# Turning the normalized x by block loads and VectorE instead of TensorE, in the first layer of a two-layer conditioned attention kernel

## The chip, the cores and the metric

One core of one Trainium2 chip. The metric is device microseconds of one execution. A core has TensorE (PE in the profile; its weight loads are PEld), VectorE (DVE), ScalarE (ACT), GpSimd (POOL) and SyncE (SP), which here only issues DMAs. The engines run side by side; each takes its own instructions strictly in the written order, and they wait for one another with semaphores.

## The reference

x is 32 samples of 256 tokens by 256 channels, float32, with 16 heads of 16 channels. Two layers follow one another:

```python
# first layer
xn = layer_norm(x, norm_w, norm_b)
q, k, v = xn @ q_w + q_b, xn @ k_w + k_b, (xn @ v_w + v_b) * src_mask      # split in heads
y = softmax(q k^T + mask) v                                               # per head
h = layer_norm(y, sb_norm_w, sb_norm_b) * (1 + scale) + shift             # scale, shift from cond
x = x + silu(h) @ out_w + out_b
# second layer: the same frame around linear attention
q, k = softmax(q, over a head's channels), softmax(k, over tokens)
y = q (k^T v)
```

The change touches the first layer: how xn of a sample gets its channels onto the partitions, so that it can be multiplied by the weights.

## The kernel before

The first layer is a pipeline over the samples. Each pass of a loop `for t in range(B)`, written out once per engine, is a turn, and in it several samples are worked on at different stages: in turn t TensorE makes q, k and v of sample t, the score blocks for the row maxima of samples t-1 and t-2 (`rowmax`, half a sample of units behind), the score blocks for the exponentials of samples t-3 and t-4 (`scores`), the product with the values and the turning of y of sample t-4. The order within a turn is written out by hand on each engine; there is no planner.

What happens to x of sample n before, by functions and lines:

- SP loads it into one of two tiles `xt` (`xload`, L266).
- VectorE takes its statistics (`stats`, L1004 and L1006, one half of the tokens at a time).
- GpSimd normalizes it (`xnorm`, L437 to L447): a small addition, a power, a negation, and two tensor_scalar into `xn`, tokens on the partitions. It stands in turn n-1, ahead of the splits.
- TensorE turns it with four transposes into the PSUM tile `psX` (`xturn`, L1676), in turn n behind the first `scores`.
- ScalarE rounds `psX` into `xT` (`xturned`, L681), and VectorE puts the remainder into `xT2` (`xlow`, L1104). Products are made from a high and a low part of each operand.
- TensorE makes q and k (`qk`) and v (`vals`) of it, into `psX` again. ScalarE takes q and k from there with a bias, GpSimd splits them in a high and a low part (`split`, L471 and L474), and SP copies the parts into the operand tiles of the scores (`parts`, L311 to L319); VectorE adds a bias to v (`vbias`, L1114).

Around it, in a turn: VectorE reduces eight blocks of scores to row maxima (`reduce`, L1098, called by `maxima(t, 0)` to `maxima(t, 7)`; the fourth row maximum is `maxima(t, 3)`); GpSimd's `csplit` (L483, L485) splits the finished maxima of sample t-2 and waits for the reduction of `maxima(t, 4)`; TensorE turns them (`cturn`, L1651), ScalarE copies them (L697) and SP stores them as shifts among the operands (`c_in`, L323). `vmask` (L494) masks v. y of sample t-4 comes from the values' product (L1639) through ScalarE (L703) and two turnings on TensorE (`yturn`, L1664), is divided (`divide`, L1122 and L1124) and gets statistics (`ystats`, L1130 and L1132) on VectorE, is normalized by GpSimd (`ynorm`, L456 to L464) and stored by SP (`ystore`, L327). `for_later` (L1047 to L1081) is a small piece of preparation of the second layer per turn.

y already goes the way that x gets by the change: `ynorm` writes it in blocks of 32 by 32, `ystore` stores it, the second layer's `yload` (L349) loads it back as blocks with four DMAs of 64 KB, and VectorE turns each block in place with one transpose instruction (`yt_`, L1139).

Also touched: `xbias` (L516) on GpSimd adds the first layer's output bias to x of samples 4 and up into `xo`, and SP stores that (`xstore`, L340) for the second layer; samples below `BIASED` get the bias in the second layer (`xb_`).

The order of a turn on the queues that matter: GpSimd `ynorm(t-5)`, `csplit(t-2)`, `vmask(t-1)`, `xnorm(t+1)`, `split(t, 0)`, `split(t, 1)`, `xbias(t+1)`. SP `xstore(t)`, `xload(t+2)`, `ystore(t-5)`, `parts(t, 0)`, `c_in(t-2)`, `parts(t, 1)`.

Of the kernel before, what the change touches and what calls it, by code (L numbers as in the profile page):

```python
# [14 lines left out]
B = 32  # L15
T = 256
# [26 lines left out]
BIASED = 4  # L43
# [42 lines left out]
def bass_cond_seq_kernel(nc, x, cond, mask_f, mask_i, weights, emb, cols, rows, ident_d, diag_d, fill, out):  # L86
# [3 lines left out]
    fd = nc.dram_tensor("y_second", (B, 128, 2 * D), F32, kind="Internal").ap()  # L90
    yd = nc.dram_tensor("y_normed", (B, 128, 2 * D), F32, kind="Internal").ap()

    with ExitStack() as ctx:
# [85 lines left out]
        xo = sb("xo", [128, 2, D])  # L179
# [39 lines left out]
        s_w0, s_w1 = sem("s_w0"), sem("s_w1")  # L219
        s_lw = [sem(f"s_lw{i}") for i in range(3)]  # L220
# [43 lines left out]
        def _(sp):  # L264
# [123 lines left out]
            for t in range(TURNS):  # L388
                if BIASED <= t < B:
                    xstore(t)  # L390
                if ok(t + 2):
                    sp.wait_ge(s_xn, t + 1)
                    xload(t + 2)
                if ok(t - 5):
                    ystore(t - 5)
                if t < RING:
# [5 lines left out]
                if ok(t):  # L402
                    parts(t, 1)
                if t + 1 < RING:
# [22 lines left out]
        def _(g):  # L427
# [4 lines left out]
            def xnorm(n):  # L432
# [11 lines left out]
                if n >= 1:  # L444
                    g.wait_ge(s_xtr, n)
                for k in range(2):
                    ins = g.tensor_scalar(xn[:, k, :], xt[n % 2][:, k, :], nm[:, k:k + 1], rs[:, k:k + 1],  # L447
                                          ALU.add, ALU.mult)
                ins.then_inc(s_xn, 1)

# [59 lines left out]
            def xbias(n):  # L510
                if n == BIASED:
                    g.wait_ge(s_ld[3], 16 * LOADS[3])
                else:
# [81 lines left out]
            for t in range(B):  # L595
                if ok(t - 5):
# [59 lines left out]
        def _(a):  # L656
# [20 lines left out]
            def xturned(n):  # L677
                a.wait_ge(s_xtr, n + 1)
                if n >= 1:
                    a.wait_ge(s_vm, n)  # L680
                a.activation(xT[:, :, :].bitcast(F32R), psX[:, :].rearrange("p (k t) -> p k t", k=2),  # L681
                             ACT.Identity).then_inc(s_xT, 1)
# [47 lines left out]
            def xn_(n):  # L730
# [3 lines left out]
                else:  # L734
                    a.wait_ge(s_xtr, B)
# [262 lines left out]
        def _(v):  # L998
# [107 lines left out]

            def vbias(n):
# [260 lines left out]
            for t in range(B):  # L1368
# [7 lines left out]
                if ok(t) and t not in RAMP:  # L1376
# [4 lines left out]
                if t >= 1 and ok(t + 1):  # L1381
                    stats(t + 1, 0)
# [747 lines left out]
```

## Time and profile before

| | |
|---|---|
| median of 3 runs | 880.62 us (878.69 to 880.62) |
| the profiled execution | 881.35 us |
| its span, first to last instruction | 879.6 us |
| mean granted clock of TensorE | 0.996 |
| TensorE, VectorE, ScalarE, GpSimd busy | 847.8, 781.5, 676.7, 640.8 us |

The first layer takes the first 540 us, the second the rest. A timeline row is: start us, duration us, engine, line, operation, out<-in, count of merged instructions, and in brackets the engine's idle time just before and what ended it. Where an instruction overlaps the end of the one before it, its start is earlier than that end; costs within a queue are therefore read from start to start. In a row of busy times by stretch the engines stand in the order PE, PEld, DVE, ACT, POOL, each with its count of instructions. A duration in a DMA row of SP is the time that its issue took; the landing is told apart.

### The profile page before, as it was taken

To read this page: it belongs to the slowest core of one execution; us is meant where nothing else is said; L and a number is where in the kernel's file an instruction comes from. 1 tells how busy PE (TensorE), PEld (TensorE's weight loads), DVE (VectorE), ACT (ScalarE), POOL (GpSimd) and SP (SyncE) were. 2 spreads that over 40 slices of the span, in tenths; PEclk is the share of its full clock that TensorE was granted. 3 is DMA by queue.
4 is the path that set the end of the run, shared out by engine and by line. 5 is a ranking of instruction groups with operands and counts; after the bars stand their busy time and mean duration, and the time that the engine had idled before them with its cause. 6 is when DMAs were issued, how large, how long until landed. Compare 5 with 4: busy or idle time off the path is not lost.

```text
span 879.6 us, 23654 instructions
## 1 busy us (share of the span) xinstructions
PE 847.8 (96%) x8196; PEld 695.5 (79%) x8196; DVE 781.5 (89%) x1608; ACT 676.7 (77%) x1200; POOL 640.8 (73%) x1123
## 2 busy tenths in 40 slices
PE   5899999999999999999999988999999999999996
PEld 5677777777777777787777656899999999999996
DVE  5699999999999999999998866899999999999976
ACT  2247676777777777777777795899999999999975
POOL 3375767676777767676767247888888888988875
PEclk9899999999999999999999999999999999999999
DMA  7845454535354454535353414244444444444311
GB/s 256 268 153 175 151 177 152 184 129 201 137 179 160 154 183 152 176 137 201 129 190 127 159 51 122 73 144 143 132 144 136 139 139 133 139 137 149 112 32 61
DMA packets 111127, 130.06 MB, mean 148 GB/s; under 512 B 11232, under 2 KB 70592, under 8 KB 110880
## 3 DMA queue, kind: packets, MB, share of 16 engines
q1 hardware_dynamic: 111008, 128.55, 44.4%
q8 instruction: 66, 1.08, 0.5%
q14 instruction: 53, 0.43, 0.2%
HBM read 42.68 MB, written 31.29 MB: 84 GB/s over the span
## 4 chain that ended last, share of the span: by engine, by line
PE 88%; DVE 6%; issue 3%; POOL 1%; ACT 1%; SPq 0%; DMA 0%; DVEq 0%; ACTq 0%; POOLq 0%
PE psX L1518 16%; PE psY L1639 13%; PE psT L1518 10%; PE psM L1518 9%; PE psT L1618 6%; PE psT L1597 5%; PE psY L1518 5%; PE psT L1799 4%; PE psM L1618 3%; PE psY L1664 3%; PE psY L1752 3%; PE psT L1529 3%; PE psM L1597 3%; PE psX L1676 2%; DVE sb_cm L1098 1%
## 5 line engine op out<-in xcount | busy, mean ns | idle before, releaser
L1098 DVE TENSOR_REDUCE sb_cm<-psT 128x4 f32<-128x1024 f32 x168 | 202.6, 1217 | 12.9 <-PE psT L1618 12.7
L670 ACT ACTIVATE sb_P<-psT 128x1024 f32<-128x1024 f32 x176 | 177.7, 1025 | 28.2 <-PE psT L1597 13.8
L1639 PE MATMUL psY<-sb_P,sb_Vp 128*17 128x256 f32 x2048 | 129.4, 381 | 1.8 <-DVE sb_yr L1124 1.2
L1098 DVE TENSOR_REDUCE sb_cm<-psM 128x4 f32<-128x1024 f32 x88 | 107.1, 1217 | 8.0 <-PE psM L1618 7.9
L1518 PE MATMUL psX<-sb_xT,sb_W0h 128*128 128x256 f32 x488 | 94.3, 295 | 0.0
L670 ACT ACTIVATE sb_P<-psM 128x1024 f32<-128x1024 f32 x80 | 81.9, 1024 | 12.9 <-PE psM L1597 6.8
L1639 PEld LDWEIGHTS psY<-sb_P,sb_Vp 128*17 128x17 f32 x2048 | 50.2, 97 | 47.7 <-issue 4.7
L474 POOL TENSOR_TENSOR sb_qp<-sb_qp 128x512 fp32r<-128x512 f32 x64 | 82.0, 1281 | 5.3
L1618 PE MATMUL psT<-sb_Ks,sb_Qs 64*128 64x256 f32 x672 | 74.9, 305 | 2.7 <-DVE sb_cm L1098 1.4
L1518 PEld LDWEIGHTS psX<-sb_xT,sb_W0h 128*128 128x128 f32 x488 | 72.0, 193 | 4.6 <-ACT sb_qp L689 0.2
L1597 PE MATMUL psT<-sb_Qs,sb_Ks 64*128 64x256 f32 x704 | 73.9, 294 | 1.6 <-ACT sb_P L670 1.4
L456 POOL TENSOR_SCALAR sb_ve<-sb_mv 128x2 f32<-128x2 f32 x32 | 7.3, 228 | 91.4 <-DVE sb_mv L1132 91.3
L1618 PEld LDWEIGHTS psT<-sb_Ks,sb_Qs 64*128 64x128 f32 x672 | 50.4, 186 | 27.0 <-issue 13.4
L681 ACT ACTIVATE sb_xT<-psX 128x512 fp32r<-128x512 f32 x32 | 19.1, 597 | 61.1 <-PE psX L1676 61.1
L1597 PEld LDWEIGHTS psT<-sb_Qs,sb_Ks 64*128 64x128 f32 x704 | 52.6, 185 | 17.0 <-DVE sb_cm L1098 9.5
L689 ACT ACTIVATE sb_qp<-psX,sb_bq 128x256 f32<-128x256 f32 x122 | 51.1, 472 | 13.4 <-PE psX L1518 13.4
L531 POOL TENSOR_TENSOR sb_rs<-sb_ve,sb_ph 128x2 f32<-128x2 f32 x63 | 55.0, 872 | 5.2
L1518 PE MATMUL psX<-sb_xT,sb_W0l 128*128 128x256 f32 x244 | 49.2, 283 | 0.0
L1799 PE MATMUL psT<-sb_BD,sb_v 128*128 128x136 f32 x256 | 37.9, 291 | 4.2 <-DVE sb_BD L1217 3.0
L464 POOL TENSOR_SCALAR sb_Yn<-sb_yr,sb_nm,sb_rs 128x256 f32<-128x256 f32 x64 | 39.0, 614 | 3.3
L1664 PE MATMUL psY<-sb_ident,sb_yT 128*128 128x128 f32 x256 | 38.8, 274 | 2.6 <-DVE sb_yr L1124 1.4
L575 POOL TENSOR_TENSOR sb_v<-sb_v,sb_qm 128x512 f32<-128x512 f32 x32 | 34.2, 1070 | 9.6 <-DVE sb_qm L1306 9.3
(210 smaller groups left out, 2565.0 us busy)
## 6 DMA issues: line engine op xcount, KB each, us to landing
sb_Qs<-sb_qp SPq DMA_DIRECT2D x96, 256.0 KB
sb_Ks<-sb_qp SPq DMA_DIRECT2D x96, 256.0 KB
sb_xt<-in_x SPq DMA_DIRECT2D x32, 256.0 KB, 3.1
y_normed<-sb_Yn SPq DMA_DIRECT2D x32, 256.0 KB, 2.0
sb_u<-y_normed SPq DMA_DIRECT2D x128, 64.0 KB, 2.5
out<-sb_v SPq DMA_DIRECT2D x31, 256.0 KB, 2.4
x_biased<-sb_xo SPq DMA_DIRECT2D x28, 256.0 KB, 2.8
sb_u<-x_biased SPq DMA_DIRECT2D x28, 256.0 KB, 3.0
```

The costliest lines, as they stand in the source:

```text
L464: ins = g.tensor_scalar(Yn[n % 2][:, :, :, k, :].rearrange("p a i c -> p i a c"), yr[:, k, :].rearrange("p (i a c) -> p i a c", i=2, a=4), ...
L474: g.tensor_tensor(qp[w][:, 1, :, :].bitcast(F32R), qp[w][:, 1, :, :], qp[w][:, 0, :, :], ALU.subtract)\
L531: g.tensor_tensor(rs[:, k], ve[:, k], ph[:, :], ALU.pow).then_inc(e_rs[l], 1)
L670: a.activation(P[G % 4][:, :], pairs[place["S", n, g][0]][:, :], ACT.Exp).then_inc(s_ex, 1)
L689: ins = a.activation(qp[w][:, 1, o, :], home("qk"[w], n)[:, T * o:T * o + T], ACT.Identity, bias=bq[:, 2 * w + o:2 * w + o + 1])
L1098: v.tensor_reduce(cm[n % 2][:, 4 * j:4 * j + 4], scores, AX.X, ALU.max, negate=True).then_inc(s_mx, 1)
L1518: ins = pe.matmul(dst, part(lhs[a], d, o), part(rhs[b], d, r), start=(m == 0), stop=(m == 5))
L1597: ins = pe.matmul(pair[:, c:c + 256], Ks[n % RING][p:p + 64, g, 128 * m:128 * m + 128].bitcast(F32R), Qs[n % RING][p:p + 64, g, :].bitcast ...
L1618: ins = pe.matmul(pair[:, c:c + 256], Qs[n % RING][p:p + 64, j, 128 * k:128 * k + 128].bitcast(F32R), Ks[n % RING][p:p + 64, j, :].bitcast ...
L1639: ins = pe.matmul(psY[32 * j:32 * j + 17, y0:y0 + T], Vp[n % RING][:, m, 4 * gr + j, :], Pj[:, c0:c0 + 256], start=(m == 0), stop=(m == 1))
L1664: ins = pe.transpose(psY[:, 128 * q:128 * q + 128], yT[n % 2][:, q, 128 * k:128 * k + 128], ident[:, :])
L1799: ins = pe.matmul(R[i][:, 256 * f:256 * f + 136], qe[n % 2][:, f, 128 * i:128 * i + 128], BD[:, 2 * (n % 2) + f, :], start=True, stop=True)
```

## The change

From sample 6 on (`BY_BLOCK`), the normalized x of the first layer is not turned on TensorE. `xnorm` runs one turn earlier (sample t+2 in turn t) and writes in blocks into `xs`; SP stores it to DRAM (`nstore`, ahead of `parts(t, 0)`) and loads it back as blocks into `xB` with four DMAs (`nblocks`, behind `parts(t, 1)`, waiting for the store's landing); VectorE turns the blocks into `xF` (`xturn`, in turn t for sample t+1, behind `maxima(t, 3)`); ScalarE rounds `xF` into `xT`, and `xlow` moves from VectorE to the head of GpSimd's turn. `xload` and `stats` move one turn ahead to suit. The second `yturn` of a turn moves from behind `vals` to ahead of it, and `divide(t-4, 1)` ahead of `vbias`. `xbias` moves to GpSimd's turn's beginning, begins at sample 8 instead of 4, and writes into `xn`, whose place `xo` takes; samples 4 to 7 get their bias in the second layer. The core of the diff:

```diff
+BY_BLOCK = 6
-BIASED = 4
+BIASED = 8
...
-        xo = sb("xo", [128, 2, D])
+        xo = xn
+        xs = sb("xs", [128, 4, 2, 2, 32])
+        xB, xF = (sb(n, [128, 2, T]) for n in ("xB", "xF"))
...
+            def nstore(n):
+                sp.wait_ge(s_xn, n + 1)
+                sp.dma_start(xnd[n], xs[:, :, :, :, :].rearrange("p a i k c -> p (a i k c)")).then_inc(s_nd, 16)
+            def nblocks(n):
+                sp.wait_ge(s_nd, 16 * (n - BY_BLOCK + 1))
+                if n > BY_BLOCK:
+                    sp.wait_ge(s_xf, n - BY_BLOCK)
+                by_block = xnd[n].rearrange("(b s) (a e) -> a s b e", s=32, a=4)
+                tile = xB[:, :, :].rearrange("p k t -> p (k t)").rearrange("p (b e) -> p b e", b=4)
+                for q in range(4):
+                    sp.dma_start(tile[32 * q:32 * q + 32, :, :], by_block[q]).then_inc(s_nb, 16)
...
             for t in range(TURNS):
-                if BIASED <= t < B:
-                    xstore(t)
-                if ok(t + 2):
+                if BIASED <= t + 1 < B:
+                    xstore(t + 1)
+                if ok(t + 2) and t < BY_BLOCK - 1:
                     sp.wait_ge(s_xn, t + 1)
                     xload(t + 2)
+                if ok(t + 3) and t >= BY_BLOCK - 1:
+                    sp.wait_ge(s_xn, t + 2)
+                    xload(t + 3)
                 if ok(t - 5):
                     ystore(t - 5)
...
+                if ok(t + 2) and t + 2 > BY_BLOCK:
+                    nstore(t + 2)
...
                     parts(t, 1)
+                if t + 2 == BY_BLOCK:
+                    nstore(t + 2)
+                if ok(t + 2) and t + 2 >= BY_BLOCK:
+                    nblocks(t + 2)
...
+            def xlow(n):
+                g.wait_ge(s_xT, n + 1)
+                g.wait_ge(s_vm, n)
+                g.tensor_tensor(xT2[:, :, :].bitcast(F32R), xF[:, :, :], xT[:, :, :], ALU.subtract).then_inc(s_xl, 1)
...
             def second(t):
                 if ok(t - 1):
                     rs_(t - 1, 0, e_xn)
+                if t < BIASED:
+                    xb_(t)
...
             for t in range(B):
+                if t >= BY_BLOCK:
+                    xlow(t)
+                if BIASED <= t + 1 < B:
+                    xbias(t + 1)
                 if ok(t - 5):
                     ynorm(t - 5)
                 if ok(t - 2):
                     csplit(t - 2)
                 if ok(t - 1):
                     vmask(t - 1)
-                if ok(t + 1):
+                if t + 1 < BY_BLOCK:
                     xnorm(t + 1)
+                elif ok(t + 2):
+                    xnorm(t + 2)
                 if ok(t):
                     split(t, 0)
                     split(t, 1)
-                if BIASED <= t + 1 < B:
-                    xbias(t + 1)
+                if t + 2 == BY_BLOCK:
+                    xnorm(t + 2)
...
+            def xturn(n):
+                v.wait_ge(s_nb, 64 * (n - BY_BLOCK + 1))
+                if n > BY_BLOCK:
+                    v.wait_ge(s_xl, n)
+                v.transpose(xF[:, :, :].rearrange("p i t -> p (i t)").rearrange("p (q b s) -> p b q s", q=4, b=4),
+                            xB[:, :, :].rearrange("p k t -> p (k t)").rearrange("p (b q c) -> p b q c", b=4, q=4))\
+                    .then_inc(s_xf, 1)
...
                 maxima(t, 3)
+                if t >= BY_BLOCK and ok(t + 1):
+                    xturn(t + 1)
                 if t >= 4:
                     for_later(t - 4)
                 maxima(t, 4)
-                if t >= 1 and ok(t + 1):
+                if 1 <= t < BY_BLOCK - 1:
                     stats(t + 1, 1)
+                elif t >= BY_BLOCK - 1 and ok(t + 2):
+                    stats(t + 2, 1)
...
+                if t >= BY_BLOCK:
+                    divide(t - 4, 1)
+                if t + 1 == BY_BLOCK:
+                    xturn(t + 1)
                 if ok(t):
                     vbias(t)
-                if ok(t - 4):
+                if ok(t - 4) and t < BY_BLOCK:
                     divide(t - 4, 1)
+                if t + 2 == BY_BLOCK:
+                    stats(t + 2, 0)
+                    stats(t + 2, 1)
...
                 scores(t, 0)
-                if ok(t):
+                if t < BY_BLOCK:
                     xturn(t)
...
-                if ok(t):
-                    vals(t)
-                if ok(t - 4):
+                if t >= BY_BLOCK:
+                    yturn(t - 4, 1)
+                vals(t)
+                if 4 <= t < BY_BLOCK:
                     yturn(t - 4, 1)
```

## Rows read from the trace of the kernel before

**Rows 1.** Busy time in a stretch of one turn (length, engines, clock, DMA share, GB/s).

```profile
199.35:214.50 15.15, 15.15 (x181) 11.45 (x177) 14.05 (x25) 11.25 (x17) 10.81 (x20) 1.00 0.47 163
```

**Rows 2.** Waits from 150 to 500 us, the longest: us in total, times, longest.

```profile
POOL sb_ve L456 <- DVE sb_mv L1132: 72.7, 23, 6.0
```

**Rows 3.** Timeline of TensorE around the turnings of x in two turns.

```profile
213.79 0.66 PE L1676 MATMUL psX<-sb_ident,sb_xn 128*128 128x128 f32 x4
214.38 1.92 PE L1639 MATMUL psY<-sb_P,sb_Vp 128*17 128x256 f32 x32
...
228.96 0.66 PE L1676 MATMUL psX<-sb_ident,sb_xn 128*128 128x128 f32 x4
```

**Rows 4.** Timeline of VectorE: the work for later in two turns, and vbias.

```profile
205.50 0.24 DVE L1064 COPY sb_BD<-sb_diag 128x8 f32<-128x8 f32 x2
...
220.68 0.35 DVE L1069 TENSOR_SCALAR sb_W1h<-sb_W,sb_col 128x256 fp32r<-128x256 f32 x1
...
227.72 0.69 DVE L1114 TENSOR_TENSOR sb_vb<-psX,sb_rb 128x512 f32<-128x512 f32 x1
228.33 0.25 DVE L1122 RECIPROCAL sb_rd<-psY 128x16 f32<-128x16 f32 x1
```

**Rows 5.** Timeline of GpSimd in the turn of 205.50.

```profile
204.23 0.23 POOL L456 TENSOR_SCALAR sb_ve<-sb_mv 128x2 f32<-128x2 f32 x1 [3.07 <-DVE sb_mv L1132]
...
207.10 0.22 POOL L483 TENSOR_SCALAR sb_cx<-sb_cm 128x32 fp32r<-128x32 f32 x1 [0.37 <-DVE sb_cm L1098]
...
211.13 0.62 POOL L471 TENSOR_SCALAR sb_qp<-sb_qp 128x512 fp32r<-128x512 f32 x1
```

**Rows 6.** Timeline of SP's DMA issues in that turn, from y's store on.

```profile
206.75 0.32 SPq L327 DMA_DIRECT2D y_normed<-sb_Yn  x1
207.11 0.59 SPq L314 DMA_DIRECT2D sb_Qs<-sb_zero  x1
211.77 1.29 SPq L317 DMA_DIRECT2D sb_Qs<-sb_qp  x2
213.14 0.58 SPq L319 DMA_DIRECT2D sb_Qs<-sb_qp  x1
213.76 0.56 SPq L323 DMA_DIRECT2D sb_Qs<-sb_ct  x1
214.36 1.08 SPq L311 DMA_DIRECT2D sb_Ks<-mask_parts  x2
215.49 1.22 SPq L317 DMA_DIRECT2D sb_Ks<-sb_qp  x2
216.77 0.59 SPq L319 DMA_DIRECT2D sb_Ks<-sb_qp  x1
```

**Rows 7.** L349, y's block loads: issue, landing min/median/max; two stores' median landings (page).

```profile
497.20 1.89 SPq L349 DMA_DIRECT2D sb_u<-y_normed  x4
...
DMA to landing us min/median/max: 2.0/2.5/4.1
...
y_normed<-sb_Yn SPq DMA_DIRECT2D x32, 256.0 KB, 2.0
...
x_biased<-sb_xo SPq DMA_DIRECT2D x28, 256.0 KB, 2.8
```

**Rows 8.** Groups by line, 100 to 500 us (L1139: 500 to 870): busy, mean ns.

```profile
L464 POOL TENSOR_SCALAR sb_Yn<-sb_yr,sb_nm,sb_rs 128x256 f32<-128x256 f32 x54 | 32.8, 611 | 2.8
...
L516 POOL TENSOR_TENSOR sb_xo<-sb_xt,sb_rb 128x512 f32<-128x512 f32 x25 | 32.1, 1283 | 0.0
...
L447 POOL TENSOR_SCALAR sb_xn<-sb_xt,sb_nm,sb_rs 128x256 f32<-128x256 f32 x50 | 27.2, 549 | 2.7
...
L1104 DVE TENSOR_TENSOR sb_xT<-psX,sb_xT 128x512 fp32r<-128x512 f32 x25 | 17.0, 681 | 0.0
...
L1139 DVE STREAM_TRANSPOSE sb_yF<-sb_u 128x512 f32<-128x512 f32 x32 | 22.4, 701 | 0.0
```

**Rows 9.** Busy time between the layers, columns as in rows 1.

```profile
520.00:560.00 40.00, 35.15 (x284) 28.50 (x281) 29.96 (x82) 28.18 (x58) 31.14 (x57) 1.00 0.30 82
```

More of the change, by code:

```diff
@@ L443, in xnorm @@
                 g.wait_ge(s_rs, 3 * n + 3)
-                if n >= 1:
+                if n > BY_BLOCK:
+                    g.wait_ge(s_nd, 16 * (n - BY_BLOCK))
+                elif 1 <= n < BY_BLOCK:
                     g.wait_ge(s_xtr, n)
                 for k in range(2):
-                    ins = g.tensor_scalar(xn[:, k, :], xt[n % 2][:, k, :], nm[:, k:k + 1], rs[:, k:k + 1],
-                                          ALU.add, ALU.mult)
+                    if n < BY_BLOCK:
+                        ins = g.tensor_scalar(xn[:, k, :], xt[n % 2][:, k, :], nm[:, k:k + 1], rs[:, k:k + 1],
+                                              ALU.add, ALU.mult)
+                    else:
+                        ins = g.tensor_scalar(xs[:, :, :, k, :].rearrange("p a i c -> p i a c"),
+                                              xt[n % 2][:, k, :].rearrange("p (i a c) -> p i a c", i=2, a=4),
+                                              nm[:, k:k + 1], rs[:, k:k + 1], ALU.add, ALU.mult)
                 ins.then_inc(s_xn, 1)
+            def xlow(n):
+                g.wait_ge(s_xT, n + 1)
+                g.wait_ge(s_vm, n)
+                g.tensor_tensor(xT2[:, :, :].bitcast(F32R), xF[:, :, :], xT[:, :, :], ALU.subtract).then_inc(s_xl, 1)
             def ynorm(n):
@@ L677, in xturned @@
             def xturned(n):
-                a.wait_ge(s_xtr, n + 1)
+                if n < BY_BLOCK:
+                    a.wait_ge(s_xtr, n + 1)
+                    src = psX[:, :].rearrange("p (k t) -> p k t", k=2)
+                else:
+                    a.wait_ge(s_xf, n - BY_BLOCK + 1)
+                    src = xF[:, :, :]
                 if n >= 1:
                     a.wait_ge(s_vm, n)
-                a.activation(xT[:, :, :].bitcast(F32R), psX[:, :].rearrange("p (k t) -> p k t", k=2),
-                             ACT.Identity).then_inc(s_xT, 1)
+                a.activation(xT[:, :, :].bitcast(F32R), src, ACT.Identity).then_inc(s_xT, 1)
             def qk(n, w):
@@ L734, in xn_ @@
                 else:
-                    a.wait_ge(s_xtr, B)
+                    a.wait_ge(s_xtr, BY_BLOCK)
+                    a.wait_ge(s_xs, 16 * (B - BIASED))
                 for i in range(2):
@@ L1375, in _ @@
                 maxima(t, 1)
-                if ok(t) and t not in RAMP:
+                if t < BY_BLOCK and t not in RAMP:
                     xlow(t)
@@ L1390, in _ @@
                 maxima(t, 4)
-                if t >= 1 and ok(t + 1):
+                if 1 <= t < BY_BLOCK - 1:
                     stats(t + 1, 1)
+                elif t >= BY_BLOCK - 1 and ok(t + 2):
+                    stats(t + 2, 1)
                 maxima(t, 5)
@@ L1682, in qk @@
                     pe.wait_ge(s_xl, n + 1)
+                    if n >= BY_BLOCK:
+                        pe.wait_ge(s_vb, n)
                 elif n >= 2:
```

8 lines of the change are left out of this document (added).

## The prediction

> **What bounds the kernel now.** I read the page's totals first (TensorE busiest, VectorE next), then the busy time by stretch for a turn of the first layer, the waits of that layer, and one turn on each engine's timeline. In the middle of the first layer TensorE is busy for the whole of a turn, 15.15 of 15.15 us at a granted clock of 1.00, and VectorE for 14.05 [rows 1]. A turn is the distance between two turnings of x on TensorE, 213.79 to 228.96, so 15.17 us [rows 3]. The longest wait is GpSimd's for VectorE's statistics of y, 72.7 us in 23 turns, 3.2 each [rows 2]: GpSimd has room. So TensorE sets the pace and VectorE follows 1.1 us behind it: whoever takes work from TensorE may not put a wait of more than that on VectorE.
>
> **What the change takes from TensorE.** In turns 6 to 31, 26 of them, the four transposes of x go: 213.79 to 214.38, 0.59 us each turn [rows 3], 15.3 us in all if nothing else ends later. Turning y ahead of the values' product only exchanges places.
>
> **What it gives VectorE.** xlow, 681 ns, goes to GpSimd; xturn, a transpose of the same shape as the second layer's of y, 701 ns, comes in [rows 8]. VectorE's work of 14.05 us would still let a turn be 15.17 - 0.59 = 14.58. What decides is when xturn may start.
>
> **The new path.** I follow it from one xturn to the next. Everything on it runs in the written order of its queue.
>
> 1. xturn(t+1) stands on VectorE behind the fourth reduction of turn t and ahead of the work for later and the fifth reduction. A transpose of 0.70 us lets the next instruction start after about 0.61, as vbias does, which is as long (227.72 to 228.33) [rows 4].
> 2. From the work for later (205.50 [rows 4]) by the fifth reduction, whose end releases csplit (207.10, after a wait of 0.37 us for just that), then by vmask and xnorm to the start of split (211.13) [rows 5], is 5.63 us. xnorm now writes in blocks, as ynorm does: 611 instead of 549 ns for each half [rows 8], 0.12 more. From xturn's start to the end of xnorm(t+2): 0.61 + 5.63 + 0.12 = 6.36 us.
> 3. Then SP. nstore(t+2) waits for xnorm's end as ystore does for ynorm's: 0.03 to its start (an estimate from the close succession of the rows) and 0.36 to the next issue. Then come parts and c_in, all ahead of nblocks(t+2): zeros 0.63 (0.59 and a gap), Q's high parts 1.37, Q's low 0.62, the shifts 0.60, the masks 1.13, K's high 1.28, K's low 0.64 (0.59 and a gap) [rows 6]. The sum is 6.66 us. None of these issues waits for its data. split's first output is there 0.62 us after xnorm [rows 5], its last 3.8 us after (two such operations and two like xbias, 1.28 [rows 8]); SP comes to Q's high parts after 1.02 us and to K's low part after 6.0. The store has landed by then too (2.0 us for y's [rows 7]).
> 4. nblocks issues four DMAs; a pack of four takes 1.89 us, so the fourth starts 1.46 after the first. From issue to landing the same pattern took 2.0 us at least, 2.5 in the median, 4.1 at most [rows 7]; I take the median. Then xturn(t+2) may start: 6.66 + 1.46 + 2.5 = 10.62 us after xnorm.
>
> This is a ring. xturn(t+1) holds VectorE's queue, so the fifth reduction, so GpSimd's csplit and xnorm(t+2), so the store and the block loads, so xturn(t+2). Once round is 6.36 + 10.62 = 16.98 us, and it is one turn. That is longer than TensorE's 14.58 and than the 15.17 of before, so it sets the turn: **17.0 us, 1.81 more than now**. In before's own times: xnorm ends at 211.25 and the blocks land at 221.87, while VectorE is past its fourth reduction at 220.68 [rows 4], and 0.59 earlier with TensorE's gain. It waits 1.8 us in the first such turn, and then 16.98 - 14.58 = 2.4 in each, or a little more.
>
> A rule of the Trainium skill bears on term 4: in DMA: Bandwidth & Descriptors, section "Anatomy of one DMA — SWDGE (gpsimd) path", a DMA costs a fixed 2.0 us or so, most of it the receipt for its last byte, and its bytes at 436 GB/s, fitted on GpSimd's path. An estimate by that page for 64 KB is 2.15 us; the sum would be 25 x 0.35 = 9 us lower by it, about 918.
>
> **What else is touched.** xlow on GpSimd costs about 1.28 us, as xbias does, which also reads two such tiles [rows 8]. It lies in GpSimd's wait of 3 us and ends 6.36 + 3.8 + 1.28 = 11.4 us after xturn's start, about when TensorE comes to qk: nothing, or (an estimate from that near tie) up to 0.3 us a turn, which the ring hides. Were the blocks in time, that cover would be gone. SP issues some 9.5 us in a turn of 17 (the 6.66 and 1.9 here, and two stores' and a load's). ScalarE reads xF instead of psX, as many elements: nothing. TensorE will stand idle 2.4 us a turn; in the stretch where it was busy 35.15 of 40 us its clock was 1.00 [rows 9], so the clock is charged with nothing. At the entry (turns 4 and 5) VectorE has one more pair of statistics and one more transpose than before, 1.8 us, against 2 x 1.1 idle, of which a part is only gaps between instructions: 0.4, bounds 0 and 1.8. In the second layer samples 4 to 7 get their xbias there, 4 x 1.28 = 5.1 us on GpSimd, which is busy 31.14 of 40 us around its beginning [rows 9] and so has about as much to spare in four turns: bounds 0 and 5.1, I take 1.0.
>
> **Sum**, against the profiled execution, 881.35 us (its span is 879.6): 25 turns with an xturn in this place (6 to 30) x 1.81 = 45.3; turn 31 keeps TensorE's gain, -0.6; entry +0.4; second layer +1.0. Together +46.1, so 927.4; I say 927, since the median of the three runs, 880.62, is 0.7 under the profiled one. That is 5% slower.
>
> Bounds: with landings of 2.0 the ring is 16.48, 25 x 1.31 - 0.6 = +32, 914 with nothing for the last two terms. A landing directly behind K's parts may cost more: x_biased, stored just there, lands after 2.8, y on a quiet queue after 2.0 [rows 7], so 3.3 for a block, a ring of 17.78, 25 x 2.61 + 0.8 = +66, 947. The issues' own spread, some 0.2 us a turn either way, widens this to 908 to 950.
>
> **Rivals.**
>
> - *The blocks are in time, and TensorE goes on setting the turn (faster).* Place: xturn's wait. It decides from the point where the blocks land within 8.2 us of xnorm's end (a turn of 14.58 less 6.36) instead of 10.62. Then 26 x 0.59 = 15.3 come off, 866 us, or up to 874 if xlow costs 0.3 a turn. For it: TensorE is full in every turn [rows 1], and VectorE's new work weighs as much as the old. Against it: 6.66 us of issues stand between xnorm and the loads in SP's queue. Chance 0.07.
> - *The wait is there, but does not feed itself.* If csplit and xnorm were not held by the reduction behind xturn, only a longer ring over two turns would be left: from the end of y's statistics by ynorm to xnorm's end (204.14 to 211.25) 7.1 us [rows 5], 10.6 to the landing, then from xturn to the end of y's statistics a turn on 13.2 (220.68 to 204.14 + 2 x 15.17 = 234.48 is 13.8; less xlow and part of the idle time, with xturn). Together 30.9 for two turns, 15.46 each, 0.3 more than now: about 888. Against it: csplit's own wait names the reduction [rows 5]. Chance 0.04.
> - *The loads come later than any bound.* The pack meets K's three transfers in the queue and lands at the maximum, 4.1 us: ring 18.58, 25 x 3.41 = +85, about 966. For it: SP issues K's last part just before the first block. Against it: the fourth block is issued 1.5 us after that. Chance 0.06, for all that lies over 950.
> - *Ring and gain cancel* (within 0.3% of before): that needs a ring of just 15.2 us. Chance 0.02.
>
> **How the numbers follow.** The forecast has 0.81, and nearly all of it lies in 908 to 950; the range leaves out about 2 in 10. A measurement of this kernel tells 0.3%, 2.6 us, from no change. Faster is the first rival, 0.07; within 0.3% 0.02; slower the rest, 0.91.
>
> **What would show it.** Right: turns of 17.0 us in the middle of the first layer; VectorE's transpose of xB with a wait of 2 us or more ahead of it in 24 or 25 turns, ended by a DMA, 50 to 60 us in all; TensorE idle 2.4 us a turn, mostly at the turning of the shifts (cturn), which needs csplit; the four block loads on SP behind K's low part, the first 6.7 us behind xnorm's end; TensorE's busy time some 15 us less. Wrong: blocks that land ahead of the fourth reduction's end; a turn near 14.6 would be the first rival, one near 15.5 the second. If the wait is there with another length, the landing is the term that is mis-sized.

## The result and the profile after

After the change the kernel takes 928.49 us (median of 10 runs, 925.83 to 933.11), before it 879.03 us (median of 10 runs beside them): 1.0562 times as long, with an interval from 1.054 to 1.0583. The prediction was 927 us, range 908 to 950. The profiled execution took 927.35 us and its span is 925.6.

Busy time by stretch, each from one turning of x on VectorE to the next, with the sum of all such stretches in the last line (columns as in [rows 1]):

```profile
231.88:248.23 16.35, 15.62 (x189) 11.40 (x189) 14.08 (x23) 12.00 (x17) 12.78 (x22) 1.00 0.53 182
248.23:265.81 17.58, 15.68 (x185) 11.44 (x177) 14.08 (x24) 12.24 (x18) 12.09 (x21) 1.00 0.52 177
...
301.36:319.22 17.86, 15.73 (x153) 12.55 (x153) 14.18 (x24) 9.70 (x14) 11.25 (x19) 0.81 0.41 143
...
sum 410.44, PE 371.52 PEld 279.93 DVE 339.19 ACT 271.04 POOL 289.76; mean PE 15.48 PEld 11.66 DVE 14.13 ACT 11.29 POOL 12.07
```

The sum is over 24 turns, 97.17 to 507.61: 17.10 us a turn, where [rows 3] have 15.17. VectorE's own work is what it was, 14.13 for 14.05 [rows 1]. So the time went into waiting, and the timelines of one turn show where. VectorE (the reductions shown are those of the third and the fourth row maximum):

```profile
231.88 0.71 DVE L1171 STREAM_TRANSPOSE sb_xF<-sb_xB 128x512 f32<-128x512 f32 x1 [0.42 <-DMA sb_xB<-x_normed]
232.52 0.31 DVE L1128 TENSOR_SCALAR sb_W1h<-sb_W,sb_col 128x256 fp32r<-128x256 f32 x1
...
243.36 1.23 DVE L1157 TENSOR_REDUCE sb_cm<-psT 128x4 f32<-128x1024 f32 x1 [0.60 <-PE psT L1699]
...
245.88 1.23 DVE L1157 TENSOR_REDUCE sb_cm<-psT 128x4 f32<-128x1024 f32 x1 [0.21 <-PE psT L1699]
248.23 0.71 DVE L1171 STREAM_TRANSPOSE sb_xF<-sb_xB 128x512 f32<-128x512 f32 x1 [1.13 <-DMA sb_xB<-x_normed]
```

GpSimd, whose csplit now waits 1.43 us for the reduction that [rows 5] have it wait 0.37 for; then xnorm (sb_xs), split, and xlow:

```profile
234.05 0.22 POOL L528 TENSOR_SCALAR sb_cx<-sb_cm 128x32 fp32r<-128x32 f32 x1 [1.43 <-DVE sb_cm L1157]
...
237.02 1.09 POOL L486 TENSOR_SCALAR sb_xs<-sb_xt,sb_nm,sb_rs 128x256 f32<-128x256 f32 x2
238.08 0.62 POOL L516 TENSOR_SCALAR sb_qp<-sb_qp 128x512 fp32r<-128x512 f32 x1
...
241.98 1.29 POOL L494 TENSOR_TENSOR sb_xT<-sb_xF,sb_xT 128x512 fp32r<-128x512 f32 x1
```

SP: the store, the seven groups of issues of [rows 6], and the block loads:

```profile
238.14 0.32 SPq L330 DMA_DIRECT2D x_normed<-sb_xs  x1
238.50 0.59 SPq L321 DMA_DIRECT2D sb_Qs<-sb_zero  x1
...
244.02 0.60 SPq L326 DMA_DIRECT2D sb_Ks<-sb_qp  x1
244.72 1.99 SPq L340 DMA_DIRECT2D sb_xB<-x_normed  x4
```

Read together they are the ring: xturn at 231.88, xnorm's end at 238.11, the store at 238.14, the loads at 244.72, the next xturn at 248.23. The chain of waits that ended last, on the page of the profile, has taken in the same members:

```profile
PE 45%; SPq 19%; POOL 11%; DVE 11%; DMA 6%; issue 6%; ACT 1%; POOLq 0%; DVEq 0%; ACTq 0%
```

TensorE has lost half of its 88% of before, and SP's queue, which computes nothing, has 19% of the chain.

### The profile page after: what moved, and what is told of

Same layout as the page of the kernel before. It is cut to its first block, busy times and chain, and to the rows that moved or that the text cites. A ratio compares the mean times of both kernels' runs of the same rounds, so it can differ in the third digit from the quotient of the medians.

```text
span 925.6 us, 23640 instructions
## 1 busy us (share of the span) xinstructions
PE 852.4 (92%) x8092; PEld 697.3 (75%) x8092; DVE 781.4 (84%) x1608; ACT 676.9 (73%) x1200; POOL 669.9 (72%) x1149
## 3 DMA queue, kind: packets, MB, share of 16 engines
q8 instruction: 65, 1.06, 0.5%
## 4 chain that ended last, share of the span: by engine, by line
PE 45%; SPq 19%; POOL 11%; DVE 11%; DMA 6%; issue 6%; ACT 1%; POOLq 0%; DVEq 0%; ACTq 0%
PE psT L1599 9%; PE psM L1599 8%; DMA sb_xB<-x_normed 6%; SPq L324 6%; DVE sb_cm L1157 5%; PE psX L1599 5%; PE psY L1599 4%; SPq L340 4%; PE psT L1882 3%; SPq L326 3%; SPq L318 3%; PE psY L1835 2%; PE psT L1610 2%; POOL sb_xs L486 2%; PE psY L1720 2%
## 5 line engine op out<-in xcount | busy, mean ns | idle before, releaser
L1599 PE MATMUL psX<-sb_xT,sb_W0h 128*128 128x256 f32 x488 | 100.5, 311 | 0.3 <-ACT sb_qp L747 0.2
L1678 PE MATMUL psT<-sb_Qs,sb_Ks 64*128 64x256 f32 x704 | 76.5, 301 | 26.1 <-DVE sb_cm L1157 24.5
L1599 PEld LDWEIGHTS psX<-sb_xT,sb_W0h 128*128 128x128 f32 x488 | 77.8, 208 | 4.9 <-ACT sb_qp L747 0.7
L1699 PE MATMUL psT<-sb_Ks,sb_Qs 64*128 64x256 f32 x672 | 77.5, 313 | 2.6 <-DVE sb_cm L1157 2.6
L528 POOL TENSOR_SCALAR sb_cx<-sb_cm 128x32 fp32r<-128x32 f32 x32 | 7.0, 218 | 87.2 <-DVE sb_cm L1157 87.2
L755 ACT ACTIVATE sb_ct<-psY 64x128 fp32r<-64x128 f32 x32 | 8.7, 271 | 68.3 <-PE psY L1732 68.3
L1599 PE MATMUL psX<-sb_xT,sb_W0l 128*128 128x256 f32 x244 | 52.2, 298 | 0.0
L1678 PE MATMUL psM<-sb_Qs,sb_Ks 64*128 64x256 f32 x320 | 35.7, 301 | 15.1 <-DVE sb_cm L1157 15.0
L1745 PE MATMUL psY<-sb_ident,sb_yT 128*128 128x128 f32 x256 | 42.4, 291 | 2.7 <-DVE sb_yr L1192 1.2
L1171 DVE STREAM_TRANSPOSE sb_xF<-sb_xB 128x512 f32<-128x512 f32 x26 | 18.5, 710 | 29.9 <-DMA sb_xB<-x_normed 29.8
```

The source lines that it names most:

```text
L1599: ins = pe.matmul(dst, part(lhs[a], d, o), part(rhs[b], d, r), start=(m == 0), stop=(m == 5))
L1678: ins = pe.matmul(pair[:, c:c + 256], Ks[n % RING][p:p + 64, g, 128 * m:128 * m + 128].bitcast(F32R), Qs[n % RING][p:p + 64, g, :].bitcast ...
L1699: ins = pe.matmul(pair[:, c:c + 256], Qs[n % RING][p:p + 64, j, 128 * k:128 * k + 128].bitcast(F32R), Ks[n % RING][p:p + 64, j, :].bitcast ...
L1745: ins = pe.transpose(psY[:, 128 * q:128 * q + 128], yT[n % 2][:, q, 128 * k:128 * k + 128], ident[:, :])
```

## Experiments

A kernel is the changed kernel with the edit shown, where no other is named. Times are medians; ratios are to the kernel before, with their intervals.

**1. xturn behind the next statistics.** This takes csplit's reduction out from behind xturn, and so breaks the ring, and leaves all the work.

```
                 maxima(t, 3)
-                if t >= BY_BLOCK and ok(t + 1):
-                    xturn(t + 1)
...
                 elif t >= BY_BLOCK - 1 and ok(t + 2):
                     stats(t + 2, 1)
+                if t >= BY_BLOCK and ok(t + 1):
+                    xturn(t + 1)
                 maxima(t, 5)
```

> The changed kernel with xturn one reduction later on VectorE: behind the fifth row maximum and the second half of the statistics of x, instead of behind the fourth. Ring theory: the wait for the blocks no longer stands ahead of the reduction that csplit waits for, nor of the statistics that xnorm waits for, so the ring is cut. Blocks issued 6.6 us behind the store land about 8.6 us into a turn of 14.6, VectorE comes there after about 9.2, so the wait goes from 30 us in all to under 5 and TensorE sets the turn again at 14.6 to 14.9: 866 to 874 us. Rival, the wait does not feed itself: it would shift by one reduction, and the time would come down by little, to 888 or more. Rival, the loads are late because of other traffic in the queue: the wait stays at 1 us or more a turn, 900 or more.

878.82 us, ratio 0.9985 [0.997, 1.0]. A turn is 14.99 us; the store follows xturn after 3.71 us where it was 6.31, and xturn's wait is gone: it begins at once at 235.50, as below. That the ring cost the time is shown. But the 15 us that TensorE was relieved of did not come out.

```profile
229.86 1.23 DVE L1157 TENSOR_REDUCE sb_cm<-psT 128x4 f32<-128x1024 f32 x1 [0.60 <-PE psT L1699]
...
232.38 1.22 DVE L1157 TENSOR_REDUCE sb_cm<-psT 128x4 f32<-128x1024 f32 x1 [0.23 <-PE psT L1699]
...
235.50 0.69 DVE L1171 STREAM_TRANSPOSE sb_xF<-sb_xB 128x512 f32<-128x512 f32 x1
```

**2. Loads ahead of K's parts.** The ring is left as it is, with 3 us less of SP's queue in it.

```
                 c_in(t - 2)
+                if ok(t + 2) and t + 2 > BY_BLOCK:
+                    nblocks(t + 2)
                 if ok(t):
                     parts(t, 1)
...
-                if ok(t + 2) and t + 2 >= BY_BLOCK:
+                if t + 2 == BY_BLOCK:
                     nblocks(t + 2)
```

> The changed kernel with xturn where it was, but SP issues the block loads ahead of the masks and K's parts, behind the shifts. Ring theory: the 3.0 us of those issues leave the ring, 17.1 - 3.0 = 14.1 us, which is under TensorE's 14.6, so xturn hardly waits and the turn is 14.6 to 15.2 (K's parts come 2 us later, and the row maxima that need them five units into the next turn have about 1 us to spare, so up to 0.6 us a turn may be lost there): 866 to 882 us. Rival, the loads are late because of traffic with K's parts: then the loads land earlier too, but the turn falls by the landing's excess of about 0.5 us only, 915. Rival, TensorE's clock after idle time is what costs: no forecast under 900.

893.79 us, 1.0163 [1.0142, 1.0185]. The loads follow the store after 3.61 us (6.77 before the edit) and xturn no longer waits. K's parts come 2 us later for that, and now TensorE waits ahead of the row maxima, which read them, in 14 turns of 24. The list of waits of this kernel (total, times, longest):

```profile
PE psT L1701 <- issue: 11.5, 9, 2.1
PE psM L1701 <- issue: 3.3, 5, 2.0
```

"issue" means that the profile names no releaser; it has no landing for these DMAs. That K's parts end these waits is read from their ends, which lie 2.6 to 3.1 us behind the issue of K's last part in nine turns, and 4.0 to 4.6 in the five longest. A mean turn is 15.71, and the 866 to 882 us that were expected were missed. What is taken out of the queue ahead of one transfer is put ahead of another.

**3. TensorE's work put back.** Four transposes a turn of a constant, whose result nothing reads, where the turning of x was.

```
                 if t < BY_BLOCK:
                     xturn(t)
+                else:
+                    pe.wait_ge(s_vb, t)
+                    for q in range(4):
+                        pe.transpose(psX[:, 128 * q:128 * q + 128], ident[:, :], ident[:, :])
```

> The changed kernel in which TensorE still does its four 128x128 transposes per turn from sample 6 on (of the identity, into the tile that q and k overwrite; nobody reads the result). Ring theory: TensorE has 2 us to spare in a turn of 17.1, so 0.59 us of work there cost nothing: 926 to 930 us, the same as the changed kernel within 0.5%; the transposes of before were then worth nothing there. Rival, TensorE still ends the turn (clock or order): 26 x 0.59 = 15 us more, 943. Rival, the time is lost to a lower clock after idle time: with less idle time the clock stays up, and the time falls by several us, under 922.

928.56 us, 1.0551 [1.053, 1.0572], the time of the changed kernel. TensorE's busy time is 9 us more (861.4 for 852.4) and its turn 17.07: TensorE has room in the ring, and giving it less to do is worth nothing there.

**4. Only the second turning of y ahead of the values' product**, with the division ahead of vbias, in the kernel before.

```
+                if t >= 6:
+                    divide(t - 4, 1)
+                vbias(t)
+                if 4 <= t < 6:
                     divide(t - 4, 1)
...
+                if t >= 6:
+                    yturn(t - 4, 1)
+                vals(t)
+                if 4 <= t < 6:
                     yturn(t - 4, 1)
```

> The kernel before with one part of the change alone: from turn 6 on the second turning of y stands ahead of the values' product of x, and its division ahead of vbias. Ring theory and prediction: an exchange of places on TensorE, nothing in the sum, 879 us within 2.6. Rival: VectorE's waits for TensorE (0.7 us a turn) get shorter and TensorE gets its score tiles earlier: up to 0.2 us x 26 = 5 us less; or vbias, now later, holds up the next turning of x into the same tile: up to 0.6 us x 26 = 15 us more.

879.12 us, 0.9992 [0.9977, 1.0006]: nothing, as the prediction had it.

**5. xturn at the end of the turn**, behind the second division of y (and no longer behind the fourth maximum).

```
                 maxima(t, 3)
-                if t >= BY_BLOCK and ok(t + 1):
-                    xturn(t + 1)
...
                     divide(t - 4, 1)
-                if t + 1 == BY_BLOCK:
+                if t + 1 >= BY_BLOCK and ok(t + 1):
                     xturn(t + 1)
```

> The changed kernel with xturn at the end of VectorE's turn, behind the second division of y and ahead of vbias (where sample 6 has it already). The first experiment cut the loads' ring, but its turn was 14.99 us and not 14.6. Second-ring theory, read from its trace: the second turning of y on TensorE, now ahead of the values' product, waits for the first division (yturn starts at 224.16, just behind it); from there to the third reduction of the next turn 5.70 us on TensorE, from there to the end of the next first division 9.25 us on VectorE with xturn's 0.61 in it: 14.95. With xturn behind that division the second ring is 14.34, under TensorE's 14.6: 867 to 871 us, about 1.2% under before. Rival, VectorE as a whole is full at 15 us: no gain from the place, 877 to 881. Rival, xT comes too late on ScalarE because xturn ends later: TensorE waits at qk, 880 or more.

887.38 us, 1.0071 [1.0048, 1.0095], a turn of 15.25. The rival's sign is in the list of waits: ScalarE now waits for the transposed x.

```profile
ACT sb_xT L740 <- DVE sb_xF L1171: 23.1, 22, 1.1
```

**6. Experiment 1 with y's second turning and division as before the change.**

```
-                if t >= BY_BLOCK:
-                    yturn(t - 4, 1)
                 vals(t)
-                if 4 <= t < BY_BLOCK:
+                if t >= 4:
                     yturn(t - 4, 1)
```

> The kernel of the first experiment (xturn behind the fifth row maximum) with the second turning of y back behind the values' product and its division back behind vbias, as before the change. Second-ring theory: the turning no longer stands in the way of the values' product while the division is late, so the ring of 14.95 us opens, and TensorE's 14.6 or VectorE's 14.4 and small waits set the turn: 868 to 875. Rival, VectorE is full: 877 to 881, as in the first experiment. Rival, the transposed order frees psX later for q and k: over 881.

878.95 us, 0.9986 [0.9969, 1.0003], a turn of 15.00. That part of the change has no share in what is missing either. TensorE's list has a wait for VectorE's division here too, now ahead of the values' product:

```profile
PE psY L1718 <- DVE sb_yr L1192: 3.9, 25, 0.2
```

**7. One block load of four** from sample 7 on; the other three quarters of xB are stale.

```
-                for q in range(4):
+                for q in range(4 if n == BY_BLOCK else 1):
...
-                v.wait_ge(s_nb, 64 * (n - BY_BLOCK + 1))
+                v.wait_ge(s_nb, 64 + 16 * (n - BY_BLOCK))
```

> The changed kernel (xturn behind the fourth row maximum) in which, from sample 7 on, only the first of the four block loads is issued; the other three quarters of xB keep sample 6, so x is turned wrongly for three quarters, and the time is all that counts. Ring theory: the fourth load starts 1.46 to 1.5 us after the first, and that leaves the ring: 17.1 - 1.5 = 15.6 us a turn, 24 turns, 36 us less: 892 us (889 to 897). Rival, the wait is for the landing of the pack as a whole, with the traffic of K's parts ahead of it in the queue: the first load is nearer to that traffic and would land as late as the fourth: 915 or more. Rival, the clock: TensorE still idles 1 us a turn, its clock falls as often, over 905.

903.77 us, 1.026 [1.0235, 1.0285]: 24.7 us less than the changed kernel and not 36. Where the load was on time, xturn stood 2.3 us behind its issue and the turn was 15.2 us: the ring's pieces, 6.3, 6.6 and 2.3, give just that, and in most of these turns the reduction ahead of xturn ends within 0.1 us of the landing, so the ring and VectorE's own queue are nearly tied there. Six samples' loads (9, 14, 17, 22, 25 and 30) came 1.6 us or more later than that, and these six are among the nine late ones of the changed kernel, of which below. The rival of the clock has a share: the granted clock is 0.90 in four turns, and in three of these, where xturn waits for nothing, the turn is 16.5 to 16.8 us.

**8. Only the bias of samples 4 to 7 in the second layer**, in the kernel before.

```
-BIASED = 4
+BIASED = 8
...
+                if t < BIASED:
+                    xb_(t)
```

> The kernel before with one part of the change alone: x of samples 4 to 7 gets its bias in the second layer (four more additions of 1.28 us on GpSimd there, four fewer in the first layer). Prediction's term: +1.0 us, bounds 0 and 5.1; so 879 to 884. Rival: GpSimd is the second layer's second bound and all of it comes through, 884 or more.

882.98 us, 1.0025 [1.0011, 1.0038]: 2.2 us more by the interval's middle, where the sum had 1.0.

Experiments 1, 5 and 6 left a question: with the store's ring cut, what holds a turn at 15.0 and not at 14.6? In experiment 1 TensorE, too, waits once a turn: its list has y's second turning behind VectorE's division.

```profile
PEld psY L1745 <- DVE sb_yr L1192: 6.5, 20, 0.3
```

VectorE waits for TensorE's third and fourth row maximum (0.60 and 0.23 above), TensorE for VectorE's division: a second ring, through both engines, with xturn on VectorE's stretch between them. In one turn of experiment 1 TensorE takes 5.70 us from y's turning behind the division (224.16) to the third row maximum (229.86), and VectorE from there to the next such turning (239.11) 9.25, with xturn in it. The last four kernels test it.

**9. xturn directly behind the first division**, out of that stretch.

```
                     divide(t - 4, 0)
+                if t >= BY_BLOCK and ok(t + 1):
+                    xturn(t + 1)
                 maxima(t, 7)
```

> The turning of x(t+1) stands directly behind the first division of y, ahead of the eighth maximum; y's second turning stays ahead of the values' product as in the change. Theory, two rings: with the turning there the store's ring has over 3 us of room, and the ring from the third reduction over the first division of y and TensorE's part behind it to the third row maximum holds 8.6 us of VectorE and 5.7 us of TensorE, 14.3 us; the other, over the second division, about 14.5 us. A turn is then set by TensorE's own work, 14.6 us, and the time is 867 to 873 us. Rival: transposed x now comes too late on ScalarE, or VectorE has no such room (as with the turning at the end of the turn, 887 us): a turn of 15.0 us or more and 877 us or more.

884.55 us, 1.0051 [1.0033, 1.0069], a turn of 15.25: worse, and the rival's time, but xT late on ScalarE, which it named, is not in the list. The wait for the division is gone from TensorE's list; in its place the row maxima wait for the reductions that free their PSUM tiles.

```profile
PEld psT L1699 <- DVE sb_cm L1157: 11.0, 28, 0.6
```

**10. Experiment 9 with two samples fewer in the second layer.**

```
-BIASED = 8
+BIASED = 6
```

> As the kernel with the turning behind the first division, and only samples 0 to 5 get their bias in the second layer (BIASED = 6): samples 6 and 7 have it added in the first layer, by one addition of GpSimd and one store each. The eight in the second layer instead of four cost 2.2 us when tried alone, so two fewer give back about 1.1 us: 1 us below the kernel of the same call with eight. Rival: the two stores more, on SP's queue in turns 5 and 6 where the loads of the blocks begin, take this back: no difference.

883.42 us, 1.0033 [1.0015, 1.0051]: 1.1 us less than experiment 9 by the medians, as expected, but the two intervals overlap.

**11. Experiment 1, and VectorE turns a quarter of x** from sample 7 on; the other three quarters of xF are stale. The instruction takes 298 ns for 695.

```
...
+                if n > BY_BLOCK:
+                    dst, src = dst[:, 0:1, :, :], src[:, 0:1, :, :]
+                v.transpose(dst, src).then_inc(s_xf, 1)
```

> The kernel with the turning of x behind the fifth maximum (878.8 us), and from sample 7 on VectorE turns only a quarter of x, so that three quarters of the transpose are stale: part of the computation is left out. The instruction is then about 0.2 to 0.3 us for 0.6. Theory: VectorE's part of the ring from the third reduction over the division of y sets the turn, so the turn shortens by all that the instruction does, 0.35 to 0.45 us in 24 turns, 9 to 11 us: 868 to 871 us. Rival: the turn is set by something else (TensorE, or loads of the sample's parts), and the time stays at 877 to 880 us.

872.72 us, 0.9914 [0.9891, 0.9937]. A turn is 14.65 us in the median, 0.34 shorter for 0.40 of VectorE's work, and 14.71 in the mean, since some loads come late. TensorE's wait for the division, 7.8 us in 24 turns between 100 and 480 us of experiment 1, is 1.6 us in 6 turns here. In place and sign this is the second ring. The gain, 6.1 us of the 9 to 11 expected, is smaller; that TensorE, busy for nearly all of such a turn, takes over before all of it is won is likely, and no run separates it from the late loads.

**12. Experiment 1, half of x's statistics in the gap ahead of the third maximum, and BIASED = 6.**

```
+                if t >= BY_BLOCK and ok(t + 2):
+                    stats(t + 2, 0)
                 maxima(t, 2)
...
-                elif t >= BY_BLOCK - 1 and ok(t + 2):
+                elif t == BY_BLOCK - 1:
                     stats(t + 2, 0)
```

> The kernel with the turning of x behind the fifth maximum (878.8 us, a turn of 14.99 us), with two edits: the first half of x's statistics (0.42 + 0.18 us on VectorE) stands ahead of the third maximum, where VectorE waits 0.60 us a turn for TensorE's third row maximum, and no longer behind it; and samples 6 and 7 get their bias in the first layer (BIASED = 6, 1.1 us less by the pair of runs with eight and six). All of the computation is done. Theory, a ring of VectorE from the third reduction over the division of y and TensorE from there to the third row maximum: its VectorE part loses 0.56 us, and the turn goes to TensorE's own work, about 14.6 us as with a quarter of x turned: 24 turns by 0.35 us and 1 us, 868 to 871 us. Rival 1: VectorE's whole work of a turn is the bound, and where the statistics stand is all one: 877 to 878 us. Rival 2: the third row maximum waits in turn for what is now late, the pair of PSUM tiles that the second reduction frees, and the wait grows again by as much: 875 to 878 us.

876.47 us, 0.9952 [0.9936, 0.9968]: of all kernels that do the whole computation the shortest, and below the kernel before. But the turn is still 14.97 us. VectorE's timeline has no wait at the third maximum any more, and one of 0.76 us at the fourth:

```profile
230.01 1.22 DVE L1157 TENSOR_REDUCE sb_cm<-psT 128x4 f32<-128x1024 f32 x1
...
232.54 1.23 DVE L1157 TENSOR_REDUCE sb_cm<-psT 128x4 f32<-128x1024 f32 x1 [0.76 <-PE psT L1701]
```

That is the second rival by its time, with the wait in another place: it was to grow again at the third maximum. The ring closes through the fourth row maximum as well, so work moved only from behind the third to ahead of it does not leave it. Of the 2.4 us to experiment 1, the bias explains about 1.1; the rest is too little to assign.

## Why the prediction was right, and where it was not

**The ring, its members and its length: right.** Pieces of a turn, mean of 24, beside the terms:

| piece | predicted us | measured us |
|---|---|---|
| xturn to the store's issue | 6.39 | 6.31 |
| the store to the first block's issue | 6.63 | 6.77 |
| the first block's issue to xturn (pack 1.46, landing 2.5) | 3.96 | 4.02 |
| a turn | 16.98 | 17.10 |

Experiment 1 shows the cause: with the same work and the ring cut, 50 us are gone. Experiment 2 shows SP's queue as its member, by another price for it, and experiment 3 that TensorE is none.

**The landing: the mean was right, the shape was not**, and so the mean was in part luck. There are few landings at the median of 2.5. In 15 of the 24 turns xturn begins 3.45 to 3.85 us after the first issue, mean 3.58, which leaves 2.1 for the landing; in the other 9 it is 4.09 to 5.48, mean 4.75. All 9 windows, from the first issue to xturn, contain a transfer on an instruction queue (q8 or q14, listed by the profile beside the queue of the data, q1); of the 15 others 3 do. The DMA table of a punctual window (244.7 to 248.3) and of a late one (261.2 to 265.9), queue by queue (packets, MB, share):

```profile
q1 hardware_dynamic: 979, 1.00, 82.6%
```

```profile
q1 hardware_dynamic: 1049, 1.08, 71.9%
q8 instruction: 1, 0.02, 1.2%
```

9 times 1.17 us is 10.5 us, a fifth of the loss. The traces of the experiments say more. Samples 9, 14, 17, 22, 25 and 30 are late in experiments 1, 5, 6, 7, 9, 10, 11 and 12 as well, though their turns begin at other times. In experiment 3, which gives TensorE's queue more instructions and leaves the loads where they are, all six are on time (3.5 to 4.0 us from the first issue to the last landing), and samples 11, 16, 21, 26, 28 and 31 are late (4.2 to 5.1), each with a transfer on q8 in its window. In experiment 2 the five long waits for K's parts have such a transfer too. So the lateness goes with the instruction streams and not with the data. That this fetch of instructions is the cause is very likely; no run takes it away altogether.

An estimate of 2.15 us for 64 KB, by the Trainium skill's rule for a DMA (DMA: Bandwidth & Descriptors, "Anatomy of one DMA — SWDGE (gpsimd) path"; fitted on GpSimd's path, where these loads are SP's), agrees with the punctual landings, 2.1 us; the prediction's sum by it was 918, and the measurement decides for the longer mean.

**VectorE's wait: present, and half as long.** Predicted were 2.4 us a turn and 50 to 60 in all. The page's group:

```profile
L1171 DVE STREAM_TRANSPOSE sb_xF<-sb_xB 128x512 f32<-128x512 f32 x26 | 18.5, 710 | 29.9 <-DMA sb_xB<-x_normed 29.8
```

It waits in 23 turns of the 24 or 25 foretold, about 1.2 us a turn. The step that failed took all of 16.98 - 14.58 as VectorE's wait for the DMA. But VectorE goes on waiting for the row maxima ahead of it, 20.4 us in the 24 turns: 0.60 and 0.21 in the turn shown, where xlow no longer fills the first of the two gaps (experiment 1, without late loads, has 0.60 and 0.23). And in 9 turns it waits for y's first turning by TensorE, ahead of the first division:

```profile
DVE sb_rd L1190 <- PE psY L1745: 14.5, 9, 2.3
```

Each of these waits brings VectorE later to xturn and makes the wait there shorter (in two of them it is gone).

**TensorE's idle time: less, in another place, with another releaser.** It was put at 2.4 us a turn and is 1.62 (17.10 - 15.48). It was put at cturn, behind csplit. The page has it at the scores just ahead of cturn, whose PSUM tile a reduction behind xturn has still to free:

```profile
L1678 PE MATMUL psT<-sb_Qs,sb_Ks 64*128 64x256 f32 x704 | 76.5, 301 | 26.1 <-DVE sb_cm L1157 24.5
...
L1678 PE MATMUL psM<-sb_Qs,sb_Ks 64*128 64x256 f32 x320 | 35.7, 301 | 15.1 <-DVE sb_cm L1157 15.0
```

The prediction took the wait by name (csplit), and not the first instruction on TensorE that needs anything of VectorE's late queue. The sign "TensorE's busy time some 15 us less" failed as well: the page has 852.4 us for 847.8. There are 8092 matmuls for 8196, but at a mean clock of 0.982 for 0.996 they take longer, x's products (L1599, before L1518) 311 ns in the mean for 295.

**The clock: charged with nothing, and it did fall.** In 9 of the 24 turns the granted clock is 0.81 to 0.91 and in the others 1.00. Those 9 have an idle time of 1.5 to 3.4 us on TensorE; turns with 0.7 to 2.0 kept 1.00. The longest, and the matmuls behind it at the level of 1.2 GHz, 0.78 and 1.05 us for 0.48 and 0.64 at 2.4:

```profile
303.49 0.79 PE L1678 MATMUL psM<-sb_Qs,sb_Ks 64*128 64x256 f32 x4 [3.43 <-DVE sb_cm L1157]
...
304.72 0.78 PE L1599 MATMUL psX<-sb_xT,sb_W0h 128*128 128x256 f32 x2
305.30 0.63 PE L1599 MATMUL psX<-sb_xT,sb_W0l 128*128 128x256 f32 x2
305.72 1.05 PE L1599 MATMUL psX<-sb_xT,sb_W0h 128*128 128x256 f32 x4
```

These are the same 9 turns in which VectorE waits 1.3 to 2.3 us for y's turning (above). In the ring that wait only takes the place of xturn's: experiment 3, with more for TensorE to do and a mean clock of 0.987 for 0.982, has the same time. Where the ring is shorter, the price shows. In experiment 2 two turns at 0.91 take 18.36 and 18.17 us, and one with as long an idle time (2.00 for 2.12 and 1.94) that kept 1.00 takes 16.72: some 1.5 us a turn. Experiment 7's three turns at 0.90, above, are 1.3 us or more over its usual 15.2. The row on which the step rested [rows 9] gives idle time in sum and not how long one gap was: it was the wrong row for it.

**xlow on GpSimd: right.** 1.29 us at 241.98, ending 11.39 us after xturn's start (11.4 predicted), and nobody waits for it here.

**The sum.** 46.1 us predicted, 46.0 between the two profiled executions, and 49.5 between the medians. Both profiled executions can be laid side by side at the same instructions. At vbias of turn 2, ahead of everything that the change touches, the one after is already 3.67 us ahead, by VectorE's timeline of before and of after:

```profile
47.63 0.69 DVE L1114 TENSOR_TENSOR sb_vb<-psX,sb_rb 128x512 f32<-128x512 f32 x1
```

```profile
43.96 0.69 DVE L1182 TENSOR_TENSOR sb_vb<-psX,sb_rb 128x512 f32<-128x512 f32 x1
```

Over the profiled executions of all kernels here this point lies between 43.96 and 47.63, without regard to the edit (44.78 in experiment 4, 47.53 in 10): scatter of the start. From there to the work for later of turn 6, after 97.81 and before 99.32, the change loses 2.2 us (predicted: 0.4 and the first stall of 1.8), in 24 turns 46.2 (24 x 1.81 = 43.4), and behind them 1.3 (-0.6 + 1.0 = 0.4). That is 49.7, as the medians have it. So the agreement of the predicted 46.1 with the profiled 46.0 is chance; the ring is 0.12 too short in 24 turns, and the second layer's bias is 2.2 for 1.0, inside its bounds.

**The first rival's price was wrong**, and with it the sentence that a turn could be 14.58 because VectorE's work weighs as much as the old. The blocks are in time in experiments 1 and 6, and the time is 879 us and not 866 to 874. (The 866 also left out the sum's entry and bias terms, 0.4 and 1.0. With 2.2 measured for the bias and 24 turns of 14.99 for 14.58, 9.8 us, it becomes 878.) The work is as much, but not in the same place. In the kernel before, xlow stood where VectorE waits for TensorE's third row maximum anyway, and left 0.28 of that wait:

```profile
216.05 0.68 DVE L1104 TENSOR_TENSOR sb_xT<-psX,sb_xT 128x512 fp32r<-128x512 f32 x1
217.01 1.23 DVE L1098 TENSOR_REDUCE sb_cm<-psT 128x4 f32<-128x1024 f32 x1 [0.28 <-PE psT L1618]
```

Taken away, it leaves a wait of 0.60 (experiment 1): from the second reduction's start to the third's it was 2.09 us and is 1.81, so 0.28 of its 0.68 are gained. xturn of 0.61 lies instead on VectorE's stretch between the row maxima and the division, which TensorE waits for. In the kernel before TensorE's own work set the turn, 15.17, and between 100 and 480 us no wait for the division is in its list; without the transposes its work would allow 14.58, but the second ring, with xturn in it, has no slack at 14.99. Experiment 11 supports it by the sign and two thirds of the size; the expectations of experiments 5, 6, 9 and 12, which rested on it, missed, so where exactly the ring closes on TensorE's side stays open.

## What to carry over

When work moves to an engine that waits in each turn, ask ahead of which instruction the wait stands: work inside the gap costs little (0.28 us of 0.68 here), the same work a few us later, behind these waits, may cost most of itself, though the sum of the engine's turn is the same. When an instruction that waits for a DMA is put in the middle of an in-order queue, follow what stands behind it until it comes back to that DMA: if it does, the whole way, issues in the DMA queue included, is the length of a turn. A ring is cut by moving the waiting instruction behind the last one that feeds it, and then the next ring has to be looked for before a gain is promised.

## What the runs showed of the hardware

- Data loads of 64 KB landed about 2.1 us after the last one's issue in 15 turns, and 0.5 to 1.9 us later in 9 whose windows all had an instruction transfer. The page's table of queues has 65 of these with 1.06 MB on q8 and 54 with 0.44 MB on q14. The Trainium skill (Runtime: NRT & Kernel Launch, "Instruction fetch mechanics") has instructions refilled in blocks of 16 KiB by a DMA queue of their own, at a cost mostly hidden. The size agrees with q8, 16.3 KB each, and not with q14, 8.1 KB each. What a fetch cost the engine that it feeds the profile does not tell; the kernel's own loads were late beside it.
- SP's issue of one of K's parts took 2.15 us for 0.60 in the turn at 301.36, and the block loads came 8.15 us behind the store for 6.6, though SP waited for nothing that the profile shows. A transfer on q8 lies in that window too. In the 24 turns 11 of SP's issues took over 0.3 us more than the median of their line, and 10 of them overlap a transfer on q8.
- VectorE's block transpose is 0.70 us for 128x512 and 0.30 for 128x128 (experiment 11): by these two, an estimate of 0.16 us that does not go with the size.
